# Eleven unread products fewer at the start, three more ahead of a turning, and one weighing behind a rotation

**Profile.** One profiled execution on the slowest core, in us unless ns is written; L12 is line 12 of the kernel. 1 busy time (PEld: TensorE's weight loads), 2 busy tenths in 40 slices (PEclk: granted clock), 3 DMA queues, 4 the chain that ended last, 5 costly groups with the idle time before them and its releaser, 6 DMA issues.

```text
span 203.8 us, 3436 instructions; the slowest of 8 cores (199.9 to 203.8 us)
## 1 busy us (share of the span) xinstructions
PE 191.9 (94%) x1162; PEld 144.8 (71%) x1162; DVE 151.6 (74%) x433; ACT 101.9 (50%) x225; POOL 35.8 (18%) x38
## 2 busy tenths in 40 slices
PE   7999999997999889999999899998999999999984
PEld 2476888885878558877868798863558998665463
DVE  2166689555599798599797779798888699486990
ACT  3199658448413357953426856504434613355243
POOL 1325750012005411612610100001000200110000
PEclk9999999999699999999999999999999999999999
DMA  6899781058200000560000073000000000000001
GB/s 115 247 270 332 219 157 43 2 96 184 113 0 5 0 0 0 134 258 0 5 0 2 3 251 138 2 0 0 0 3 0 0 3 0 0 2 5 0 0 51
DMA packets 5734, 13.44 MB, mean 66 GB/s; under 512 B 635, under 2 KB 2645, under 8 KB 5717
## 3 DMA queue, kind: packets, MB, share of 16 engines
q1 hardware_dynamic: 5573, 13.12, 23.5%
q10 hardware_dynamic: 144, 0.11, 0.2%
HBM read 12.90 MB, written 0.32 MB: 65 GB/s over the span
## 4 chain that ended last, share of the span: by engine, by line
PE 53%; DVE 25%; issue 8%; ACT 8%; POOL 4%; DVEq 0%; ACTq 0%
PE bank L662 9%; PE bank L1689 6%; PE bank L1503 5%; PE bank L81 4%; PE bank L83 3%; PE bank L82 3%; DVE moe_act L637 3%; POOL ret_y_rstd L939 3%; PE bank L1307 3%; PE bank L1382 2%; PE bank L591 2%; DVE moe_gated L624 2%; PE bank L876 2%; PE bank L1316 2%; DVE diff_products L1549 2%
## 5 line engine op out<-in xcount | busy, mean ns | idle before, releaser
L611 ACT ACTIVATE moe_gelu<-bank,small 128x256 f32<-128x256 f32 x68 | 31.5, 476 | 24.3 <-PE bank L83 24.2
L81 PE MATMUL bank<-moe_xh,fc1h 128*128 128x256 f32 x126 | 40.9, 325 | 0.5 <-DVE moe_gated L624 0.2
L662 PE MATMUL bank<-moe_act,fc 128*128 128x256 f32 x136 | 36.7, 389 | 1.0 <-DVE moe_act L637 1.0
L82 PE MATMUL bank<-moe_xh,fc1l 128*128 128x256 f32 x126 | 35.8, 284 | 0.0
L83 PE MATMUL bank<-moe_xl,fc1h 128*128 128x256 f32 x126 | 35.7, 283 | 0.0
L624 DVE SCALAR_TENSOR_TENSOR moe_gated<-bank,small,moe_gelu 128x256 f32<-128x256 f32 x60 | 28.0, 478 | 7.5 <-ACT moe_gelu L611 7.0
L1689 PE MATMUL bank<-ones 128*128 128x512 bf16 x115 | 31.3, 409 | 1.1 <-DVE moe_chosen L435 1.1
L662 PEld LDWEIGHTS bank<-moe_act,fc 128*128 128x128 f32 x136 | 23.3, 189 | 8.1 <-DVE moe_act L637 2.8
L637 DVE SCALAR_TENSOR_TENSOR moe_act<-moe_weights,small,moe_gated 128x256 f32<-128x256 f32 x54 | 25.8, 496 | 3.5 <-issue 2.2
L81 PEld LDWEIGHTS bank<-moe_xh,fc1h 128*128 128x128 f32 x126 | 24.3, 193 | 3.7 <-issue 1.6
L82 PEld LDWEIGHTS bank<-moe_xh,fc1l 128*128 128x128 f32 x126 | 24.3, 193 | 0.8 <-issue 0.5
(11 more groups left out here) (249 smaller groups left out, 313.0 us busy)
## 6 DMA issues: line engine op xcount, KB each, us to landing
moe_weights<-spread_weights SPq DMA_DIRECT2D x10, 640.0 KB, 8.6
load_fc<-in_fc1T SPq DMA_DIRECT2D x3, 384.0 KB, 9.1
fc<-in_fc2T SPq DMA_DIRECT2D x3, 256.0 KB, 9.4
load_fc<-in_fc1T SPq DMA_DIRECT2D x2, 256.0 KB, 5.1
load_fc<-in_fc1T SPq DMA_DIRECT2D x1, 512.0 KB, 9.3
ret_rope<-in_rope SPq DMA_DIRECT2D x1, 512.0 KB, 7.9
moe_weights<-spread_weights SPq DMA_DIRECT2D x1, 512.0 KB, 8.0
ret_attn_w<-in_attnW SPq DMA_DIRECT2D x1, 384.0 KB, 8.9
```

Source lines behind the costliest of these rows:

```text
L81: pe.matmul(out, w_hi, x_hi, start=start, stop=False)
L82: pe.matmul(out, w_lo, x_hi, start=False, stop=False)
L611: act.activation(self.GS[:, g % self.GATES, :], self.gx_banks[g % 3][:, 0:CN], ACT.Gelu, bias=self.env.b1[:, i, 1:2]).then_inc(self.gelu_d ...
L662: pe.matmul(y, env.fc2[:, i * P:(i + 1) * P], self.A[:, g % self.ACTS, :], start=(i == 0), stop=(i == SLOTS - 1)).then_inc(self.y_step, 1)
```

**Old kernel.**

- time, median of 3: 205.61 us
- the profiled execution's own time: 205.63 us
- span of the slowest core (core 0): 203.8 us
- TensorE busy, of that span: 191.9 us (94%)
- VectorE / ScalarE / GpSimd busy: 151.6 / 101.9 / 35.8 us
- unread products (L1689): 115, 31.3 us busy
- spans of cores 0, 4, 7: 203.8, 203.7, 203.7 us, granted clock 0.992
- span of core 2: 203.1 us, granted clock 1.000
- spans of cores 1, 3, 5, 6: 200.7, 199.9, 200.1, 200.6 us, granted clock 1.000

**Computes.**

```python
x = L0_attn_X                                       # (16, 256, 128)
x = x + 0.5 * L0_ffn(layernorm(x))                  # 2 shared slots + 15 experts, top 3 of 15
x = x + L0_attn(layernorm(x))                       # retention with rotated Q and K
x = x + 0.5 * L0_ffn(layernorm(x))                  # the same experts again
x = x + 0.5 * L1_ffn(layernorm(x))                  # fp4 feed forward
x = x + L1_attn(layernorm(x))                       # differential attention
x = x + 0.5 * L1_ffn(layernorm(x))

def L0_ffn(x):
    scores = softmax(x @ gate_w.T)
    w, idx = top_k(scores, 3); w = w / sum(w)       # spread to comb (T, 15)
    h = einsum('td,efd->etf', x, fc1_w) + fc1_b     # h = (xh, g)
    a = gelu(g) * xh * geglu_mult
    y = einsum('etd,te->td', einsum('etf,edf->etd', a, fc2_w) + fc2_b, comb)
    return y + shared(x)
```

**Modification.** In TensorE's list the unread products at the start go from 27 to 16, and three are put between the down product of row 1's first routed expert (slot 2) and the turning of retention's Q and K of row 0. In VectorE's list the weighing of that expert goes behind the second half of retention's rotation of row 0.

```diff
         self.pe_first(pe)
-        self.pe_keep(pe, 7, 27)
+        self.pe_keep(pe, 7, 16)
         moe.pe_turn_x(pe, 0)
@@
         moe.pe_down(pe, 1, 2)
+        self.pe_keep(pe, 4, 3)
         ret.pe_turn_qk(pe, 0)
@@
         ret.dve_rope(dve, 0, 0)
         load.dve_picks(dve)
+        ret.dve_rope(dve, 0, 1)
         moe.dve_weigh(dve, 1, 2)
-        ret.dve_rope(dve, 0, 1)
         moe.dve_gate(dve, 1, 4)
```

**Forecast.** TensorE was taken to bound the kernel, busy 94% of the slowest core's span. Gains of 1.6 us (start), 0.1 us (middle) and 0.6 us (clock) sum to 2.3 us, taking 205.6 to 203.3 us, range 202.0 to 205.3.

**Effect.** The edit saved 0.62% of the run time.

The change makes the kernel a little faster: 203.79 us median (203.29 to 205.25, 14 runs) against 205.48 us (204.15 to 223.04, 14 runs); ratio 0.9938, 95% interval 0.9913 to 0.9962. On 205.48 us that is 1.3 us, between 0.8 and 1.8. Ratios and intervals leave out executions in a slower state of the chip, as that of 223.04 us.

A forecast was written before the change was run, and what follows sets the result against it.

The forecast's parts named there:

- the term of 1.6 us: Row 0's broadcast weights, 28 to 38 us: of the 2.3 us head start, 1.6 us was counted to reach the end.
- The start: First turning: eleven fewer unread products release it 2.3 us earlier, at about 7.7 us, still behind its input.
- the 0.6 us: TensorE at 52 to 56 us: a fuller engine may save the clock, which falls to 0.61 there; 0.6 us gained.
- The prediction's own way to the other side: Near 30 and 50 us: TensorE idles longer, clock falls on every core, 208 us; slower by over 1% had chance 0.07.
- The middle: Row 0's Q and K turning: rotation first removes 0.77 us of wait, three products cost 0.64 us; 0.13 us gained.

**Why the prediction was right in its direction and too large in its size.**

The forecast was 203.3 us with "faster by over 1%" as the likeliest outcome; measured are 203.79 us and 0.6%. The time lies in the range of 202.0 to 205.3 us, but the term of 1.6 us that the forecast mostly consisted of did not come from where it was put.

**The start: right in kind, too large.** The prediction let TensorE go 2.3 us earlier and, seeing that a broadcast through memory would not move by all of it, took off 0.7 us and counted 1.6 us at the end. The first turning comes 1.9 us earlier on the mean of the cores (7.25 us against 9.16). Core 0 waits 0.90 us and core 1 0.13 us for their input, and the products, which start at 0.43 us each and go over to 0.21 at 4 to 7 us, differing by core, went over later on the mean in the trace after. Cutting the start alone gave a ratio of 0.999 (0.9943 to 1.0037), 0.2 us on 206.0, and 1.6 us would be 0.992: outside. The term that failed is this 1.6 us, the count of what the broadcast lets through. Row 0's routing weights are written to memory and read back; the 15 KB write is issued 1.87 us earlier, but the broadcast that waits for its landing only 0.17 us earlier (22.57 to 22.40 us, means of eight cores). One execution of each is little, but others agree: 23.04 us with the start alone cut, 22.41 without the three products, 23.01 with 27 products at the start and the middle changed.

**The main cause of the small gain is that this write lands when the initial loads have landed, and not 1.9 us earlier with its issue.** It lands 0.17 to 0.24 us after the last load ahead of it in its queue, on all eight cores before, after, and with the start alone cut. Moving loads away from ahead of it moves its landing: 6.2 us after its issue in the changed kernel, 4.2 with three tables moved behind, 3.4 with five loads moved behind (means). The first weighing came 1.15 us earlier on the mean, as three of the cores had not waited before and had room; on the latest core it came at 30.13 us against 30.75, and at 30.73 with the start alone cut. The wait of VectorE for these weights grew from at most 2.0 us to 3.1, and TensorE stood behind it.

With five loads (960 KB, first read at 36.1 us) issued behind the broadcasts, the same changed kernel issued the broadcasts at 19.63 us, made its first weighing at 27.62 us, without that wait, and took 203.52 us against 205.42, ratio 0.9898 (0.9843 to 0.9954), which is 2.1 us. Moving only three of the loads in the kernel before gave 0.9987 (0.9943 to 1.0031): there it took away the waits for row 0's weights too (at most 0.12 us left), but gave no time that can be measured. The intervals of the changed kernel and of the one with five loads late overlap (0.9913 to 0.9962, 0.9843 to 0.9954), so that the moved loads give time back is not shown by the times; the traces show the wait gone, the latest turning of Q and K at 48.77 us instead of 51.46, and no clock that fell at 30 to 36 us.

The order in one queue is not what holds the write: with the write alone on ScalarE's queue, with nothing ahead of it, it still took 5.0 to 6.5 us to land (row 1's, with the engines nearly idle, took 1.4 us), the broadcast was issued at 21.90 us, and the kernel had 0.996 (0.992 to 0.9999). The Trainium skill, in "DMA: Bandwidth & Descriptors", section "Queues, rings and completion order", has each engine take turns between the queues it has work for, but has the increment that signals a DMA's end land only after every earlier write of that engine, across its queues. This trace fits both in part: on its own queue the write landed 0.1 to 1.8 us before the last load that was issued ahead of it, and yet only after 5.88 us on core 5. No run separates a late signal from late data.

**The clock: the 0.6 us did not come.** The prediction let the fall of the clock at 52 to 56 us vanish, and in the trace after it is gone on every core. It is gone with the start alone cut too, where two cores still waited 0.76 us for the rotated Q and K; and before, core 2 had that wait and kept its clock. So such a wait makes a fall possible and not certain, and no run shows that the middle of the change removed it. A fall came instead at 30 to 36 us: on cores 1 and 7 the granted clock is 0.83 of 28 to 38 us, after TensorE had stood for 2.98 and 1.98 us. Products 0.21 us apart instead of 0.12, at a granted clock of 0.50, are the lower level, 1.2 GHz. The last weighing of row 0 then starts later than before (38.13 us against 37.50 on core 7), so on these two cores the head start has turned into a loss by 38 us. The prediction's own way to the other side named this fall, on every core; it happened on a part of them. Over many executions falls stayed common: in six of 14 of the changed kernel the slowest core had a fallen clock (median 204.9 us, the other eight 203.7), and in 30 of the 51 of the kernel before that the experiments' ratios use (206.4 us, the others 205.3). Where in these executions the clock fell is not known. The Trainium skill, in "TensorE: Matmul & The Clock Gate", section "HAM oscillation — how this bites in real kernels", tells of a wait for a DMA that throttles the engine so that the next tile starts cold; this trace agrees on core 7, while core 6 stood for 2.5 us and kept its clock.

**The middle: too small to measure.** The prediction had 0.77 us of wait less 0.64 us of products. The wait for the rotated Q and K is gone in every trace with the swap. Swap and products alone gave 0.9961 (0.991 to 1.0012), 0.8 us at its middle and possibly nothing. Taking the three products out of the changed kernel gave 0.9926 (0.9892 to 0.996), as the whole change, and in the profiled execution the clock stayed up at 49 to 57 us without them; so the reason that the prediction gave for them, a fuller engine that keeps its clock, has no support in these runs. The short start with the swap (0.9926) is below the short start alone (0.999), which points to the swap as the part that lets some of the head start through; the intervals overlap, and that stays unproven.

**What to carry to other kernels.**

Before you count an earlier start, follow it to the first thing that goes through memory and look what the DMA engines are still carrying then: here a 15 KB write landed with the loads issued ahead of it, and hardly sooner on a queue of its own. Loads that nothing needs yet are worth trying behind the small transfer that everything waits for; here that took the wait away, and by how much it shortens the kernel is not settled. And filling a wait of some cores with unread products can cost the cores that did not have it; here nine of them made the kernel slower than the changed one though the clock stayed up.

**What was not expected of the hardware.**

In each pair of neighbouring cores one ends 2.2 to 3.6 us after the other, in the profiled executions before (203.8 and 200.7, 203.1 and 199.9, 203.7 and 200.1, 203.7 and 200.6 us) and in the one with five loads late (200.6 and 198.4, 200.8 and 198.5, 201.3 and 198.2, 200.4 and 197.9 us). The later core of a pair is the one that waits for row 1's broadcast: in the latter run cores 1, 2, 5 and 6 wait 1.0 to 1.75 us there, and their partners not at all, though all eight were level at the end of row 0 (last weighing at 34.0 to 34.8 us). Which core of a pair loses differs between kernels. That the two take the transfer from each other is my reading; no run separates it. The slowest core of that run, core 5, is one of those that wait, 1.75 us.
